# Two conditional layers: a TensorE order with five blocks of transposes, and x of duo 1 loaded ahead of W0 of pair 1

### What does this kernel compute?

```python
# x (32, 64, 256), ids0 in 2..61, ids1 in 0..7
x = x + einsum('bli,bio->blo', x, W0[ids0]) + b0[ids0][:, None, :]   # W0 (64, 256, 256)
x = x + einsum('bnh,boh->bno', x, W1[ids1]) + b1[ids1][:, None, :]   # W1 (8, 256, 256)
```

### Which lines change?

TensorE's order is rewritten, and the orders of ScalarE and VectorE with it. Blocks of transposes, counted from the first x after the W1 transposes, are five where there were seven, and those in the middle mix x of up to three duos with x1 of two turns; the last has four turns of x1 alone. A turn is one or two pairs whose x1 is transposed into one bank. The x ring has four duos for two, the x1T ring is laid out by pairs, b0 by pairs too, and the layer 1 product has two banks throughout, the other two being used for transposes. In the load queue x of duo 1 stands ahead of W0 of pair 1, and x of duos 3 to 7 move.

```diff
+TURNS = [(0,), (1,), (2,), (3, 4), (5,), (6, 7), (8,), (9,), (10, 11), (12, 13), (14, 15)]
-        xT_ring = sbuf("xT_ring", [P, 2, K, 2, P])
+        xT_ring = sbuf("xT_ring", [P, 4, K, 2, P])
-        x1T_ring = sbuf("x1T_ring", [P, 4, K, 2, P])
+        x1T_ring = sbuf("x1T_ring", [P, 8, K, P])
+        ps_prod1 = [psum(f"ps_prod1{i}") for i in range(2)]
+        ps_w1 = ps_prod1 + [psum(f"ps_turn{i}") for i in range(2)]
+        xT_bank = [ps_xT, ps_xT, ps_xT, ps_w1[2], ps_xT, ps_xT, ps_w1[2], ps_xT]
+        x1T_bank = [ps_x1T, ps_x1T, ps_w1[3], ps_x1T, ps_w1[3], ps_x1T, ps_w1[3], ps_x1T, ps_w1[3],
+                    ps_w1[2], ps_xT]
 # SyncE, the loads
+            load_x(1)
             load_w0(1, cats)
-            load_x(1)
             load_w0(2, cats)
             load_x(2)
             load_w0(3, cats)
+            cats = categories(1)
+            load_w0(4, cats)
+            load_w0(5, cats)
             load_x(3)
+            load_x(4)
+            load_w0(6, cats)
+            load_w0(7, cats)
+            load_x(5)
+            cats = categories(2)
+            load_w0(8, cats)
+            load_x(6)
+            load_w0(9, cats)
+            load_x(7)
...
 # VectorE
+            def copy_x1T(turn):
+                first, n = TURNS[turn][0], len(TURNS[turn])
+                dve.wait_ge(x1T_filled, turn + 1)
+                nc.vector.tensor_tensor(
+                    x1T_ring[:, first % 8:first % 8 + n].rearrange("p u k (h l) -> p (u k h) l", h=2),
+                    x1T_bank[turn][:, 0:n * D].rearrange("p (g l) -> p g l", l=L),
...
 # TensorE
             def transpose_x(j):
                 pe.wait_ge(x_loaded[j], 16)
-                if j and j < DUOS - 1:
-                    pe.wait_ge(xT_ready, j)
+                if j == 3:
+                    pe.wait_ge(w1_by_act, 4)
+                elif j:
+                    pe.wait_ge(xT_ready, (1, 2, 2, 3, 5, 4, 6)[j - 1])
...
             def multiply_w1(pair):
-                if pair >= 4:
-                    pe.wait_ge(out_ready, pair - 3 if pair < WIDE_FROM - 2 else pair - 1)
+                if pair >= 2:
+                    pe.wait_ge(out_ready, pair - 1)
...
             for s in range(6, S):
                 transpose_w1(s)
+            transpose_x(1)
             multiply_w0(1)
-            transpose_x(1)
             multiply_w1(0)
-            transpose_x1([1])
+            multiply_w0(2)
+            transpose_x1(1)
             transpose_x(2)
-            multiply_w0(2)
+            transpose_x1(2)
+            multiply_w1(1)
             multiply_w0(3)
-            multiply_w1(1)
-            for j in range(1, WIDE_FROM // 2 - 1):
-                transpose_x1([2 * j, 2 * j + 1])
-                transpose_x(j + 2)
-                multiply_w0(2 * j + 2)
-                multiply_w0(2 * j + 3)
-                multiply_w1(2 * j)
-                multiply_w1(2 * j + 1)
-            ...
+            multiply_w1(2)
+            multiply_w0(4)
+            multiply_w0(5)
+            transpose_x1(3)
+            transpose_x(3)
+            transpose_x(4)
+            transpose_x1(4)
+            multiply_w0(6)
+            multiply_w1(3)
+            multiply_w1(4)
+            multiply_w0(7)
+            multiply_w0(8)
+            multiply_w1(5)
+            transpose_x(5)
+            transpose_x1(5)
+            transpose_x1(6)
+            transpose_x(6)
+            transpose_x(7)
+            multiply_w1(6)
+            multiply_w0(9)
+            multiply_w0(10)
+            multiply_w1(7)
+            multiply_w0(11)
+            multiply_w0(12)
+            multiply_w0(13)
+            multiply_w1(8)
+            multiply_w0(14)
+            multiply_w0(15)
+            for turn in range(7, len(TURNS)):
+                transpose_x1(turn)
+            for pair in range(9, PAIRS):
                 multiply_w1(pair)
```

More of the change, by code:

```diff
@@ L18 @@
 DVE_PICKS = 2
-WIDE_FROM = 8
+TURNS = [(0,), (1,), (2,), (3, 4), (5,), (6, 7), (8,), (9,), (10, 11), (12, 13), (14, 15)]
 IDS_IN_RANGE = "the ids index their tables, as the reference's do"
@@ L65, in two_conditional_layers @@
         tables = sbuf("tables", [TABLE, D])
-        b0_cols = sbuf("b0_cols", [P, K, B])
+        b0_cols = sbuf("b0_cols", [P, PAIRS, K, 2])
         sum_cols = sbuf("sum_cols", [P, BLOCKS, BLOCK])
@@ L84, in two_conditional_layers @@
         ps_prod0 = [psum(f"ps_prod0{i}") for i in range(2)]
[L85 to L93, removed]
+        ps_prod1 = [psum(f"ps_prod1{i}") for i in range(2)]
[3 more added lines that the diff above has]
+                    ps_w1[2], ps_xT]
+        turn_of = {pair: i for i, pairs in enumerate(TURNS) for pair in pairs}
         ps_b0 = ps_x1T[:, 0:K * B].rearrange("p (k b) -> p k b", b=B)
@@ L177, in _ @@
             load_w0(3, cats)
+            cats = categories(1)
+            load_w0(4, cats)
+            load_w0(5, cats)
             load_x(3)
[L179 to L184, removed]
+            load_x(4)
[7 more added lines that the diff above has]
+            load_x(7)
+            load_w0(10, cats)
+            load_w0(11, cats)
+            cats = categories(3)
+            for pair in range(12, PAIRS):
+                load_w0(pair, cats)
             for j in range(DUOS - 1):
@@ L216, in copy_xT @@
                 act.wait_ge(xT_filled, j + 1)
-                nc.scalar.activation(xT_ring[:, j % 2].rearrange("p k u t -> p (k u t)"), xT_bank(j)[:, :],
+                nc.scalar.activation(xT_ring[:, j % 4].rearrange("p k u t -> p (k u t)"), xT_bank[j][:, :],
                                      COPY).then_inc(xT_ready, 1)
@@ L222, in copy_w1T @@
                 nc.scalar.activation(w1_T[:, s].rearrange("p k (o m) -> p k m o", m=K),
-                                     ps_prod1[s % 4][:, :].rearrange("p (k m o) -> p k m o", k=K, m=K),
+                                     ps_w1[s % 4][:, :].rearrange("p (k m o) -> p k m o", k=K, m=K),
                                      COPY).then_inc(w1_by_act, 1)
@@ L261, in _ @@
             pick_w1(3, subs)
[L262 to L270, removed]
+            subs = subjects(1)
+            pick_w1(4, subs)
+            pick_w1(5, subs)
+            copy_xT(3)
+            copy_xT(4)
+            pick_w1(6, subs)
+            pick_w1(7, subs)
+            subs = subjects(2)
+            pick_w1(8, subs)
+            copy_xT(5)
+            pick_w1(9, subs)
+            copy_xT(6)
+            copy_xT(7)
+            pick_w1(10, subs)
+            pick_w1(11, subs)
+            subs = subjects(3)
+            for pair in range(12, PAIRS):
+                pick_w1(pair, subs)
         @block.vector
@@ L276, in copy_w1T @@
                 nc.vector.tensor_copy(w1_T[:, s].rearrange("p k (o m) -> p k m o", m=K),
-                                      ps_prod1[s % 4][:, :].rearrange("p (k m o) -> p k m o", k=K, m=K)
+                                      ps_w1[s % 4][:, :].rearrange("p (k m o) -> p k m o", k=K, m=K)
                                       ).then_inc(w1_by_dve, 1)
@@ L297, in add_x @@
                                         x_all[:, pair, :], ALU.add).then_inc(x1_ready, 1)
-            def copy_x1T_of_pair(pair):
-                dve.wait_ge(x1T_filled, pair + 1)
+            def copy_x1T(turn):
+                first, n = TURNS[turn][0], len(TURNS[turn])
+                dve.wait_ge(x1T_filled, turn + 1)
                 nc.vector.tensor_tensor(
[L302 to L312, removed]
+                    x1T_ring[:, first % 8:first % 8 + n].rearrange("p u k (h l) -> p (u k h) l", h=2),
+                    x1T_bank[turn][:, 0:n * D].rearrange("p (g l) -> p g l", l=L),
+                    b0_cols[:, first:first + n].rearrange("p u k h -> p (u k h)").unsqueeze(2)
+                    .to_broadcast([P, n * K * 2, L]),
                     ALU.add).then_inc(x1T_ready, 1)
@@ L317, in copy_out @@
                 dve.wait_ge(rest_ready, pair + 1)
-                nc.vector.tensor_tensor(out_all[:, pair, :], prod1_bank(pair)[:, 0:D],
+                nc.vector.tensor_tensor(out_all[:, pair, :], ps_prod1[pair % 2][:, 0:D],
                                         out_all[:, pair, :], ALU.add).then_inc(out_ready, 1)
@@ L337, in _ @@
             dve.wait_ge(bias_gathered, 1)
-            nc.vector.tensor_copy(b0_cols[:, :, :], ps_b0).then_inc(b0_ready, 1)
+            nc.vector.tensor_copy(b0_cols[:, :, :, :], ps_b0.rearrange("p k (e h) -> p e k h", h=2)).then_inc(b0_ready, 1)
             nc.vector.transpose(sum_cols[:, :, :], ps_sums.rearrange("p (c i) -> p c i", i=BLOCK)
@@ L346, in _ @@
             dve.wait_ge(b0_ready, 1)
-            copy_x1T_of_pair(0)
+            copy_x1T(0)
             copy_w1T(7)
@@ L354, in _ @@
             spread_sum(1)
-            copy_x1T_of_pair(1)
             copy_out(0)
-            for pair in range(2, 4):
+            add_x(2)
+            copy_x1T(1)
+            copy_x1T(2)
+            spread_sum(2)
+            copy_out(1)
+            add_x(3)
```

(66 more changed lines are left out.)

### What did one profiled run look like?

The page is one execution under the profiler, slowest core; times in us unless marked ns, Lnnn a source line. Parts: engine busy times, 40 slices in busy tenths (PEclk is TensorE's granted clock), DMA queues, the critical chain, the costliest instruction groups (busy, mean ns, idle before and its releaser), DMA issues.

```text
span 52.1 us, 1175 instructions
## 1 busy us (share of the span) xinstructions
PE 47.3 (91%) x379; PEld 32.3 (62%) x379; DVE 29.3 (56%) x69; ACT 24.8 (48%) x44; POOL 12.6 (24%) x24
## 2 busy tenths in 40 slices
PE   1999999898899999999999999999999999999600
PEld 1778777476576648666765766659766667666200
DVE  1100254667864498386568639873688955863600
ACT  0640443144459992918573592047920079680000
POOL 4200000041023055055018105790007950000000
PEclk9999999999999999999999999999999999999999
DMA  0499999999999999999999999999981001406560
GB/s 0 71 311 371 346 389 390 404 384 376 372 374 371 386 378 373 382 379 375 382 377 379 378 377 381 387 389 369 366 285 68 10 0 53 149 0 201 193 211 12
DMA packets 10168, 14.84 MB, mean 285 GB/s; under 512 B 866, under 2 KB 5042, under 8 KB 10162
## 3 DMA queue, kind: packets, MB, share of 16 engines
q1 hardware_dynamic: 10064, 14.68, 79.6%
q10 hardware_dynamic: 98, 0.08, 0.6%
HBM read 12.67 MB, written 2.10 MB: 283 GB/s over the span
## 4 chain that ended last, share of the span: by engine, by line
PE 69%; DMA 13%; SPq 9%; issue 2%; DVE 1%
PE ps_prod L444 27%; PE ps_prod L419 27%; DMA w_all<-in_w 13%; PE ps_xT L395 6%; PE ps_x1T L429 6%; SPq L145 3%; SPq L156 3%; PE ps_prod L429 2%; SPq L148 1%; PE ps_prod L395 1%; SPq L139 1%; DVE out_all L318 1%
## 5 line engine op out<-in xcount | busy, mean ns | idle before, releaser
L237 ACT ACTIVATE w_ring<-w_T 128x512 f32 x30 | 16.9, 622 | 10.4 <-PE ps_prod L444 9.7
L207 POOL TENSOR_TENSOR out_all<-out_all,x_ring 128x256 f32<-128x256 f32 x16 | 11.7, 731 | 29.1 <-DVE out_all L322 27.9
L419 PE MATMUL ps_prod<-w_all,xT_ring 128*64 128x256 f32 x128 | 15.4, 384 | 0.4 <-DMA w_all<-in_w 0.4
L444 PE MATMUL ps_prod<-w_ring,x1T_ring 128*64 128x256 f32 x128 | 15.1, 381 | 0.0
L444 PEld LDWEIGHTS ps_prod<-w_ring,x1T_ring 128*64 128x64 f32 x128 | 8.9, 137 | 4.8 <-issue 0.9
L419 PEld LDWEIGHTS ps_prod<-w_all,xT_ring 128*64 128x64 f32 x128 | 8.6, 136 | 5.1 <-issue 1.6
L296 DVE TENSOR_TENSOR x_ring<-ps_prod,x_all 128x256 f32<-128x256 f32 x16 | 6.8, 424 | 4.6 <-PE ps_prod L419 3.8
L318 DVE TENSOR_TENSOR out_all<-ps_prod,out_all 128x256 f32<-128x256 f32 x16 | 6.8, 424 | 4.6 <-PE ps_prod L444 4.1
L322 DVE STREAM_TRANSPOSE out_all<-sum_cols 128x256 f32<-128x256 f32 x16 | 6.9, 434 | 0.0
L217 ACT ACTIVATE xT_ring<-ps_xT 128x512 f32<-128x512 f32 x7 | 4.2, 598 | 5.6 <-PE ps_xT L395 5.6
L395 PE MATMUL ps_xT<-identity,x_all 128*128 128x128 f32 x28 | 5.1, 310 | 0.0
(11 more groups left out here) (31 smaller groups left out, 13.5 us busy)
## 6 DMA issues: line engine op xcount, KB each, us to landing
w_all<-in_w SPq DMA_DIRECT2D x32, 256.0 KB, 8.2
x_all<-in_x SPq DMA_DIRECT2D x8, 256.0 KB, 8.8
w_nat<-in_w SPq DMA_DIRECT2D x4, 512.0 KB, 6.0
out<-out_all SPq DMA_DIRECT2D x7, 256.0 KB, 5.5
out<-out_all SPq DMA_DIRECT2D x2, 128.0 KB, 2.3
tables<-in_tables ACTq DMA_DIRECT2D x1, 80.0 KB, 3.1
id_rows<-in_ids ACTq DMA_DIRECT2D x1, 0.2 KB
```

The source lines that it names most:

```text
L207: nc.gpsimd.tensor_tensor(out_all[:, pair, :], out_all[:, pair, :], x1_ring[:, pair % 8, :], ALU.add).then_inc(rest_ready, 1)
L237: last = nc.scalar.activation(w1_ring[:, b % 8].rearrange("p k o -> p (k o)"), w1_T[:, bass.ds(subs[b % 8], 1)].rearrange("p a k o -> p (a ...
L419: last = nc.tensor.matmul(ps_prod0[pair % 2][half, 0:D], xT_ring[:, j % 2, k, u, half], w0_all[:, 2 * pair + h, k, :], start=(k == 0), sto ...
L444: last = nc.tensor.matmul(prod1_bank(pair)[half, 0:D], x1T_ring[:, j % 4, k, u, half], w1_ring[:, (2 * pair + h) % 8, k, :], start=(k == 0 ...
```

### What were the times without the change?

| | us |
|---|---|
| median of 3 runs | 53.52 (53.25 to 53.69) |
| profiled execution: time / span | 53.97 / 52.1 |
| TensorE matmul busy | 47.3 (91%) |
| VectorE busy | 29.3 (56%) |
| ScalarE busy | 24.8 (48%) |
| TensorE waits for W0 (L419) | 0.4, once |

### Did it help?

New time over old: 0.985, so faster.

| | before | after |
|---|---|---|
| median, us | 53.62 (6 runs) | 52.77 (6 runs, 52.45 to 52.92) |
| span of the profiled execution | 52.1 | 50.8 |
| TensorE matmul busy | 47.3 | 46.1 |
| TensorE waits for W0 | 0.4 | 0.8 (0.16 and 0.62) |
| W0 of pair 1 landed | 13.06 | 13.57 |

The ratio is 0.985, with a 95% interval of 0.981 to 0.989: about 0.8 us faster. The executions of before at 56.18 and 54.42 us are slow ones, over 1.5% above its fastest, and the ratio compares fast ones alone.

A forecast was written before the change was run, and what follows sets the result against it. TensorE was taken to bound the kernel from 13.20 to 49.03 us. Taken out 0.83 + 0.52 = 1.35 us, start 0.70 later, net gain 0.65; 53.52 - 0.65 + 0.05 for waits gives 52.9 us, range 52.4 to 53.6.

The forecast's parts named there:

- The block of x of duo 1 goes into the wait for W0: TensorE's last stretch: this block of transposes disappears from it, 0.68 us plus 0.15 for the exit, 0.83 us.
- Six blocks left become four: TensorE's last stretch: two transpose blocks fewer, each costing 0.11 + 0.15 = 0.26 us in changeovers, so 0.52 us taken out.
- W0 of pair 1 lands 0.70 us later: Load queue: 256 KB of x ahead at about 375 GB/s delays the stretch's start by 0.70 us, to about 13.9.
- New waits: TensorE waiting for W0 of pair 2 or for copies and picks, which fit narrowly; 0.05 us counted.
- The way to the other side: Late loads, then x copies behind long mixed blocks, stall TensorE about 1.1 us: 53.9 us; slower by over 1% 0.10.

### Why was the prediction right?

The forecast was 52.9 us and 52.77 was measured; before, 53.62. It took 0.60 us off; measured are 0.8 (0.6 to 1.0 by the interval). The main cause: TensorE bounds the kernel from the landing of W0 of pair 1 to the end, and that stretch shrank from 35.83 to 34.52 us, because four blocks of transposes lie in it where there were seven, while its start moved only from 13.20 to 13.70 us. That is 1.31 - 0.50 = 0.81 us, the whole measured gain (ratio 0.985, 0.981 to 0.989).

Point by point:

- **The block of x of duo 1 goes into the wait for W0, worth 0.83 us.** Right. With this block put back and its load behind W0 again the stretch was 35.34 us, 0.82 longer, and the kernel took 53.18 us.
- **Six blocks left become four, 2 x 0.26 us.** Each block was to cost 0.26 us at its two edges, the changes from matmuls to transposes and back. The mechanism was right, the size was off. The term compared the opening four transposes of x1 (0.59) with four of x inside a block (0.48), two different things. Like with like, x1 against x1 is 0.59 to 0.44 and x against x 0.68 to 0.48, so a block costs 0.30 to 0.35 us. Cutting one block in three and another in two in the changed kernel, three blocks more with the same work, lengthened the stretch by 1.25 us, of which a new wait for VectorE's copy was 0.3: 0.95 for three, 0.32 each. The two blocks fewer thus give 0.60 us. With x of duo 1 back in its own block, the stretch was still 0.49 shorter than before: 0.60 less the small waits told below.
- **W0 of pair 1 lands 0.70 us later, by 256 KB at 375 GB/s.** Near on average, too much for the two executions compared: there it was 0.51 (13.06 to 13.57). From 5 to 6 us the DMA engines of before moved 313 GB/s and those of after 381, which is 68 KB, or 0.18 us at 375 GB/s, and 0.70 - 0.18 = 0.52. But that is partly chance. The landing varies under the same order of loads up to it: 13.54, 13.57, 13.70 and 13.72 us in the four kernels with x of duo 1 ahead, 12.78, 13.06 and 13.13 in the three with it behind. The means lie 0.64 apart, single pairs 0.41 to 0.94.
- **New waits, 0.05 us allowed.** About right. The matmuls of pair 6 take 1.07 where others behind a block take 1.01, as ScalarE's copy of x of duo 3 comes just late, and the last 56 matmuls take 6.28 where 56 x 0.108 + 0.15 is 6.20: 0.14 us together. What the last 0.08 waited for stays open. W0 of pair 2 was in time.
- **What the forecast did not see** is how near the old load queue was to the next wait. With only x of duo 1 moved in the old order, load and transposes, the kernel took 53.54 us (ratio 0.998, 0.993 to 1.002) for the 53.3 that 0.83 less 0.50 us would give. In its profiled execution W0 of pair 1 came 0.63 us later than before, and with the transposes out of the way TensorE reached the second W0 of pair 5 before it had landed (21.4 us), and lost 0.30. In the changed kernel x of duo 3 stands behind that load, which lands at 20.5.

The way to the other side, 1.1 us of new waits for loads and copies of x, did not come about: after 13.70 TensorE lost no more than the 0.14 us above.

The two windows on the load stream from which the third point reads its rates, first of before, then of after (window: us, busy and count of each engine, PE clock, DMA share, GB/s):

```profile
5.00:6.00 1.00, 1.00 (x9) 0.58 (x7) 0.00 (x0) 0.45 (x1) 0.00 (x0) 1.00 0.85 313
```

```profile
5.00:6.00 1.00, 0.97 (x9) 0.78 (x9) 0.35 (x1) 0.60 (x1) 0.00 (x0) 1.00 1.04 381
```

On the edges: in a kernel where the x1 of the last block was transposed by ordinary matmuls with all 128 columns, that block still cost 0.19 us at its start and 0.17 at its end, while the x1 of two pairs, transposed in halves of 64 columns, followed the matmuls without any cost and pushed the edge behind them. The Trainium skill, TensorEngine Tiling (Array Packing), section Key Properties, says that changing the tiling mode drains TensorE, while going from tile to tile in one mode does not; the rows agree, at 0.15 to 0.20 us in and 0.15 out. In that kernel the first weight load of the halves started 0.22 us ahead of their first matmul, and that of the full-width transposes behind them together with its matmul, at 23.00.

### What carries over to other kernels?

Where an engine is full to the end, count how often its order changes tile shape, not only the work: here each visit of TensorE from 128\*64 matmuls to 128\*128 transposes and back cost 0.30 to 0.35 us, and merging visits is worth that as long as every copy still comes in time. Compare an opening group with a group of the same kind inside a block. When work is moved into a wait, move its load ahead as well, and then look at the next load in the queue: starting earlier or using up work faster can bring the next landing onto the path, as W0 of pair 5 showed. And take the landing of a load from several traces before calling a few tenths of a us an effect: here the same order of loads gave landings up to 0.35 us apart.

### What did the runs show of the hardware?

- Ordinary matmuls by the identity do the same transposes at about twice the time: 0.112 us for a record at full width, with two records for each transpose, so 0.89 for four 128 x 128 transposes of float32, where the transposes take 0.44. In halves of 64 columns, four take 0.87: there are twice as many records, and they start two at a time. The Trainium skill, TensorEngine Tiling (Array Packing), section Gotcha 2: Feature Incompatibilities, says that column tiling excludes the transpose mode for float32; no run here tried the two together. An estimate from these rows: a lone block of two transposes of x1 costs 0.22 + 0.30 = 0.52 us, and in halves, without edges, 0.43.
- 256 KB more ahead of a load put its landing off by 0.64 us on average, three traces against four, where the even rate of 375 GB/s gives 0.70. Two traces with the same order of loads up to it lie up to 0.35 us apart. The load stream also had a dip of changing depth: from 5 to 6 us it ran at 313 to 354 GB/s in the three traces with W0 there, and at 342 to 381 in those with x there. What makes the dip was not tried.
- The time from issue to landing of one 256 KB load, the second W0 of pair 5, was 8.2 us in the kernel before and 9.0 with x of duo 1 moved alone, at 12.5 and 12.4 us of the execution. A wait that hangs on one landing need not be there in every execution.
